# Where the exponential starts inside a QR loop, and how three engines enter the first qkv units

## The chip, the cores and the metric

The program runs on one core of a Trainium2 chip. The time is that of one execution on the device in microseconds (us). The kernel before was timed three times; a profile of one further execution gives the rows shown here. TensorE is called PE in the rows, VectorE DVE, ScalarE ACT, GpSimd POOL and SyncE SP.

## What is computed

Input `x` is 2 batches of 1024 tokens of 288 channels. A rotation is applied first, then a transformer block whose layer norms are modulated by a condition.

```python
U, _ = jnp.linalg.qr(P)                    # P: 288 x 64
R = expm(A)                                # A: 64 x 64 skew matrix per batch, from the condition
z = jnp.einsum('btn,nd->btd', x, U)
z_rot = jnp.einsum('btd,bde->bte', z, R)
x = x + jnp.einsum('btd,nd->btn', z_rot - z, U)
...
ada = jax.nn.silu(c) @ ada_w + ada_b       # shifts, scales and gates
x = x + gate_msa * _attention(_modulate(_layernorm(x), shift_msa, scale_msa), ...)
x = x + gate_mlp * _mlp(_modulate(_layernorm(x), shift_mlp, scale_mlp), ...)
```

Attention is within a token: its 16 heads of 18 channels attend to each other (`nthd,ntkd->nthk`). The MLP is 288 to 1152 to 288 with a GELU.

## The kernel before

Every engine has its own hand-written program; semaphores join them. An engine runs its instructions in the order written, so an instruction that waits holds back all that stands behind it. Three parts matter here.

**The QR loop** (8 to 106 us). `for k in range(LAST)`: each step eliminates one column of a 64 x 64 Gram matrix. In a step PE spreads a row over the partitions (L679 to L691, 64x65 matmuls), DVE takes a reciprocal (L1300), forms a coefficient (L1302), updates the matrix (L1305) and takes a sign (L1269), and ACT takes a root (L1076) and scales a row (L1079). PE fills the time in which it would wait: `unread(out, n)` (L579) issues one or two 128x512 matmuls whose result nobody reads, `filler` issues a piece of other work (L635: a piece of x times P, of four f32 passes; L606: a piece of the condition's transposes), at step `EXP_AT` `skew_matrix()` (L652 to L656) lays out the skew matrix, having waited until 32 small DMAs have landed (`up_in`), and from `EXP_AT + 2` on `exp_step(n)` (L670) does one product of the exponential in each step, 19 in all (3 of a series, 16 squarings). DVE finishes each with `exp_out(n)` (L1277 to L1286). With `EXP_AT` 44 the last product stands in step 64 and its `exp_out(18)` behind the loop, behind the norm factors of Q (L1324 to L1334). The rotation matrices (L731, `rot_psum`) wait for both that and `basis`, which ACT gives at L1090.

**The head of qkv** (116 to 130 us). The 2048 tokens are four chunks of four tiles. Chunk 0 is normalised by DVE (L1387), turned by PE (L884) in two halves (tiles 0 and 2, then tiles 1 and 3), modulated by ACT (L1169, twelve activations) and split into two f16 parts by DVE (L1451, `split_pair(b, h)`). `delta(t)` (L762) makes the rotation's change of tile t on PE, `rotated(t)` (L1428) adds it to X on DVE, `stat` (L1350, L1352) takes its mean and variance. Then PE issues `WARM` = 7 matmuls that nobody reads (L890) and enters the loop over units `gu`.

**The qkv loop.** `qkv(gu)` is 7 matmuls of 288 columns (L862) into one of three banks; a chunk has 12 units (4 tiles times q, k, v). ACT's `high(gu)` (L1140, for v L1132) and then DVE's `low(gu)` (L1473) empty the bank; `qkv(gu)` for gu from 3 on waits for the unit three before it (`qk_low`, or `v_copied` where it is a v). DVE's own order in the first units is: `low(0)`, `stat` of tiles 6 and 7, `norm_var(1)` (L1358), `low(1)`, `norm_scales(1)` (L1366 to L1374), then the sources of chunk 1 (L1387). `TURN_AT[0]` says ahead of which units of chunk 0 the three blocks of chunk 1 are turned (`turn`, L789), cast by ACT (L1121) and split by DVE (L1412). `turn_heads` (L814) turns finished q and k; `delta(8)` to `delta(11)` stand behind units 4 to 7.

Of the kernel before, what the change touches and what calls it, by code (L numbers as in the profile page):

```python
# [13 lines left out]
R = 64  # L14
H, DH = 16, 18
MLP = 4 * D
P = 128
# [14 lines left out]
def build(nc, x, c, pmat, wskew, bskew, qkv_w, qkv_b, proj_w, proj_b, fc1_w, fc1_b, fc2_w, fc2_b, ada_w, ada_b, out):  # L32
    with ExitStack() as ctx:
# [215 lines left out]
        EXP_AT = 44  # L249
# [24 lines left out]
        TURN_AT = ((5, 6, 7), (2, 4, 6), (2, 4, 6), ())  # L274
# [38 lines left out]
        WARM = 7  # L313
# [256 lines left out]
        def _(pe):  # L570
            def clock(out, left, cols):

                pe.matmul(out[:, 0:cols], left, left[:, 0:1].broadcast_to([P, cols]), start=True, stop=True)
# [99 lines left out]
            for k in range(LAST):  # L673
# [19 lines left out]
                if k < R:  # L693
                    out = EXPM if k < EXP_AT else SPREAD[1]
                    unread(out, 1 if k in short or k in thin else 2)
# [175 lines left out]
            for t in range(TPC, TPC + 2):  # L871
                delta(t)
                clock(PIV[1], ident[:, :], 2 * P)
            for h in range(2):
# [11 lines left out]
            for t in range(TPC + 2, 2 * TPC):  # L886
                delta(t)
            pe.wait_ge(fill_done, NFILL)
            for _ in range(WARM):
                pe.matmul(bank[6], WQ[:, 0, 0:P], WQ[:, 0, 0:CH], start=True, stop=True)  # L890
            for gu in range(NSLOT):
                n, m = divmod(gu, NQ)
                if n < NCH:
                    if m in TURN_AT[n]:
                        turn(n + 1, (TURN_AT[n].index(m),))
                    qkv(gu)
                if turn_at(gu):
                    turn_heads(*turn_at(gu))
# [340 lines left out]
        def _(dve):  # L1239
# [52 lines left out]
            for k in range(LAST):  # L1292
                j = k - LAG
                if k <= R:
# [3 lines left out]
                    if k >= LAG:  # L1298
# [6 lines left out]
                    dve.scalar_tensor_tensor(out=GA[at, k + 1:R + k + 1], in0=PIV[k % 2][at, 1:R + 1], scalar=CO[at, k:k + 1],  # L1305
                                             in1=GA[at, k + 1:R + k + 1], op0=ALU.mult, op1=ALU.add).then_inc(new, 1)
# [12 lines left out]
                if -1 <= k - EXP_AT - 2 < NEXP - 1:  # L1319
                    exp_out(k - EXP_AT - 2)  # L1320

            assert LAST - 1 - EXP_AT - 2 >= NEXP - 1
# [12 lines left out]
            exp_out(NEXP - 1)  # L1335
# [122 lines left out]
            split_pair(0, 1)  # L1458
            rotated(TPC + 2, False)
            split_pair(1, 1)  # L1460
            split_pair(2, 1)
            rotated(TPC + 3, False)
            dve.wait_ge(x_rot, TPC + 3)
            stat(0, TPC + 1)
# [12 lines left out]
            for gu in range(NSLOT):  # L1477
# [5 lines left out]
                if gu == 0:  # L1483
                    dve.wait_ge(x_rot, 2 * TPC)
                    stat(0, TPC + 2)
                    stat(0, TPC + 3)
                    norm_var(1)
# [141 lines left out]
```

## Time and profile before

| | us |
|---|---|
| three runs, median (lowest to highest) | 381.06 (379.57 to 381.27) |
| the profiled execution, its own time | 380.86 |
| its span in the profile | 379.0 |
| PE busy in the span | 365.1 (96%) |
| DVE busy | 264.8 (70%) |
| ACT busy | 198.0 (52%) |
| POOL busy | 169.9 (45%) |

PE's share says that little of its time is empty, but a busy PE can be one that issues unread matmuls, or one whose step is paced by DVE. Of the chain of work that ended last, 78% lies on PE, 11% on DVE and 6% on ACT. PE's granted clock is full in all of the 40 slices of the span.

### The profile page before, as it was taken

What the parts mean: (1) busy time and instruction counts of PE and PEld (TensorE: products, weight loads), DVE (VectorE), ACT (ScalarE), POOL (GpSimd) and SP (SyncE); (2) the same over time, 40 slices, a digit from 0 to 9 for tenths busy, and PEclk for the clock granted to TensorE, in tenths of its full rate; (3) what the DMA queues carried; (4) which work ended last, traced back from release to release, by engine and by line L of the source; (5) the groups of instructions that cost most, each with busy time, mean ns of one, the idle gap of its engine ahead of it and who ended that gap; (6) DMA issues with size and microseconds to landing.
All of it is one profiled execution on the core that took longest, in us unless ns stands there. A gap on an engine that the chain in (4) does not pass through costs nothing.

```text
span 379.0 us, 10097 instructions
## 1 busy us (share of the span) xinstructions
PE 365.1 (96%) x3995; PEld 241.3 (64%) x3995; DVE 264.8 (70%) x774; ACT 198.0 (52%) x400; POOL 169.9 (45%) x216
## 2 busy tenths in 40 slices
PE   8999999999997999999999999998999999999996
PEld 3565545566654677778876666786555666665674
DVE  1488897567767888897774445878997775663642
ACT  3236643453327688797678777667753522511100
POOL 5009999998510116766399991156000101100220
PEclk9999999999999999999999999999999999999999
DMA  5999400010000013334142031000000000000011
GB/s 156 278 342 292 137 3 4 1 19 3 2 1 2 16 33 64 69 61 72 46 75 30 2 50 22 2 0 2 0 2 16 17 31 18 16 33 16 18 47 48
DMA packets 11250, 19.35 MB, mean 51 GB/s; under 512 B 4347, under 2 KB 8031, under 8 KB 11076
## 3 DMA queue, kind: packets, MB, share of 16 engines
q1 hardware_dynamic: 7874, 13.96, 12.3%
q0 software_dynamic: 3328, 4.73, 6.7%
q8 instruction: 32, 0.52, 0.6%
q14 instruction: 16, 0.13, 0.1%
HBM read 13.88 MB, written 4.73 MB: 49 GB/s over the span
## 4 chain that ended last, share of the span: by engine, by line
PE 78%; DVE 11%; ACT 6%; issue 3%; ACTq 0%; DVEq 0%
PE psum L1009 14%; PE psum L1025 14%; PE psum L862 10%; PE psum L579 5%; PE psum L936 4%; PE psum L814 3%; PE psum L789 3%; ACT big L1192 2%; PE psum L987 2%; PE psum L679 2%; DVE scratch L1305 2%; PE psum L950 2%; PE psum L919 2%; PE psum L635 2%; DVE big L1264 2%
## 5 line engine op out<-in xcount | busy, mean ns | idle before, releaser
L1009 PE MATMUL psum<-scratch,W 128*128 128x512 f16 (+1 forms) x252 | 57.9, 379 | 0.0
L1025 PE MATMUL psum<-W,big 128*128 128x288 f16 x432 | 55.1, 286 | 0.0
L1233 ACT ACTIVATE big<-psum 128x512 f32<-128x512 f32 x36 | 21.3, 597 | 57.3 <-PE psum L1009 52.3
L567 POOL TENSOR_TENSOR X<-X,scratch 128x288 f32<-128x288 f32 x16 | 13.5, 855 | 83.6 <-DVE big L1580 83.6
L1025 PEld LDWEIGHTS psum<-W,big 128*128 128x128 f16 x432 | 42.2, 98 | 12.9
L862 PE MATMUL psum<-WQ,scratch 128*128 128x288 f16 (+1 forms) x336 | 47.6, 286 | 0.4 <-DVE stage L1473 0.4
L1009 PEld LDWEIGHTS psum<-scratch,W 128*128 128x128 f16 (+1 forms) x252 | 24.7, 98 | 25.6
L862 PEld LDWEIGHTS psum<-WQ,scratch 128*128 128x128 f16 (+1 forms) x336 | 31.3, 98 | 8.4 <-DVE stage L1473 0.7
L1192 ACT ACTIVATE big<-psum 128x1024 f32<-128x1024 f32 x32 | 31.3, 1024 | 7.9 <-PE psum L919 7.8
L1578 DVE TENSOR_SCALAR big<-big 128x512 f16<-128x512 f32 x36 | 15.6, 434 | 26.9 <-ACT big L1233 26.8
L1079 ACT ACTIVATE scratch<-psum,scratch 64x65 f32<-64x65 f32 x63 | 19.5, 309 | 26.6 <-DVE scratch L1305 26.6
L579 PE MATMUL psum<-ident 128*128 128x512 f16 x89 | 32.3, 411 | 0.0
L1121 ACT ACTIVATE scratch<-psum,MOD 128x512 f32<-128x512 f32 (+3 forms) x42 | 30.2, 773 | 3.0 <-PE psum L789 2.7
L429 POOL DMA_DIRECT2D value_rows<-scratch x16 | 10.0, 627 | 46.7 <-ACT scratch L1132 46.7
L439 POOL DMA_DIRECT2D big<-value_rows x48 | 30.3, 646 | 0.4 <-POOL scratch L557 0.3
L1140 ACT ACTIVATE stage<-psum 128x576 f16<-128x576 f32 x32 | 20.8, 650 | 12.5 <-PE psum L862 12.2
L1580 DVE SCALAR_TENSOR_TENSOR big<-big 128x512 f16<-128x512 f32 x36 | 26.3, 732 | 1.2
L1076 ACT ACTIVATE scratch<-scratch 64x1 f32<-64x1 f32 x63 | 12.8, 203 | 26.9 <-DVE scratch L1300 26.2
L562 POOL TENSOR_TENSOR X<-X,big 128x288 f32<-128x288 f32 x16 | 13.0, 825 | 23.6 <-ACT big L1204 23.2
L1531 DVE COPY WQ<-psum 128x512 f32<-128x512 f32 x15 | 9.7, 686 | 18.8 <-PE psum L936 18.8
L1300 DVE RECIPROCAL scratch<-psum 128x1 f32<-128x1 f32 (+1 forms) x65 | 10.9, 167 | 16.9 <-PE psum L691 14.6
L683 PE MATMUL psum<-scratch,ident 64*64 64x65 f32 x128 | 21.6, 251 | 0.9 <-DVE scratch L1305 0.3
(223 smaller groups left out, 784.1 us busy)
## 6 DMA issues: line engine op xcount, KB each, us to landing
X<-in_x_dram SPq DMA_DIRECT2D x4, 576.0 KB, 14.9
value_rows<-scratch POOLq DMA_DIRECT2D x16, 144.0 KB, 3.0
out_dram<-big SPq DMA_DIRECT2D x16, 144.0 KB, 1.7
big<-in_L_cond_W_dram SPq DMA_DIRECT2D x1, 2268.0 KB
big<-in_L_cond_ada_w_dram SPq DMA_DIRECT2D x2, 864.0 KB, 18.1
big<-value_rows POOLq DMA_DIRECT2D x48, 36.0 KB, 2.4
stage<-in_L_cond_fc_w_dram SPq DMA_DIRECT2D x1, 1296.0 KB, 19.1
big<-in_L_cond_fc_w_dram SPq DMA_DIRECT2D x1, 1152.0 KB
```

The costliest lines, as they stand in the source:

```text
L439: pool.dma_start(VGS[w % 6].rearrange("p (g d) -> p g d", d=32)[at:R * (m // 4) + R:4, :, 0:DH], src).then_inc(v_in[w], 16)
L579: pe.matmul(out, ones16[:, 0:P], ones16[:, 1:2].broadcast_to([P, CH]), start=True, stop=True)
L683: pe.matmul(PIV[k % 2][UPPER, 0:R + 1], ident[UPPER, k:k + 1].broadcast_to([R, R]), GA[UPPER, k:R + k + 1], start=True, stop=True).then_in ...
L862: mm = pe.matmul(UB[gu % 3][:, 0:D], HT[0:r, n % 2, a_, P * a:P * a + P], WQ[0:r, w_, D * w:D * w + D], start=(p_ == 0), stop=(p_ == 6))
L1009: mm = pe.matmul(FB[idx % 3], W1[0:r, w_, P * m:P * m + P], HT[0:r, n % 2, a_, :], start=(p_ == 0), stop=(p_ == 6))
L1025: mm = pe.matmul(YB[t % 2][:, 0:D], g[:, a_, f, cols], W2[:, w_, f, :], start=(f == 0 and a_ + w_ == 0), stop=(f == NF - 1 and w_ == 1))
L1079: act.activation(ROWS[LOWER, k % 4, :], PIV[k % 2][UPPER, 0:R + 1], ACT.Copy, scale=RHO[:, k:k + 1]).then_inc(row_ready, 1)
L1121: act.activation(dst, src, ACT.Identity, scale=MOD[0:rows, 2 * l + 1, b, batch:batch + 1], bias=MOD[0:rows, 2 * l, b, batch:batch + 1]).th ...
L1140: act.mul(dst[:, :, 0:2, :] if w else dst[:, :, 0:3:2, :], src.unsqueeze(2).broadcast_to([P, H, 2, DH]), QSCALE / (FINE * FINE)).then_inc( ...
L1192: act.activation(E[:, s_ % 2, :, :], (psum[:, 0:2, :], psum[:, 3:5, :], psum[:, 5:7, :])[score_pair(s_)], ACT.Exp, scale=DH ** -0.5 / (QSC ...
L1233: act.activation(G32[:, idx % 2, :], FB[idx % 3], ACT.Gelu, scale=1.0 / (FINE * FINE)).then_inc(gelu_sb, 1)
L1580: dve.scalar_tensor_tensor(out=GT[c_ % 2][:, 1, m, :], in0=G32[:, idx % 2, :], scalar=FINE, in1=GT[c_ % 2][:, 0, m, :], op0=ALU.mult, op1= ...
```

## The change

Four edits, all in the order of work or in its size:

- `EXP_AT` goes from 44 to 43, so the skew matrix is laid out one step earlier, every product of the exponential moves up one step, and so does every `exp_out`; the last one then stands inside the loop. Step 43 loses its unread matmul. The loop ends one (empty) step earlier, since `LAST` follows from `EXP_AT`.
- The last matrix update of QR (k = 64) takes one column in place of 64.
- The seven unread matmuls ahead of qkv are issued as 3, 2 and 2 between the turns of chunk 0; `delta(6)` goes behind `qkv(0)` and `delta(7)` behind `qkv(1)`; on DVE `split_pair(1, 1)` goes ahead of `rotated(6)` and `stat` of tile 5 behind `low(0)`.
- Chunk 1 is turned ahead of units 6, 7 and 8 in place of 5, 6 and 7, on all three engines.

```diff
-        EXP_AT = 44
+        EXP_AT = 43
...
-        TURN_AT = ((5, 6, 7), (2, 4, 6), (2, 4, 6), ())
+        TURN_AT = ((6, 7, 8), (2, 4, 6), (2, 4, 6), ())
...
-                if k < R:
+                if k < R and k != EXP_AT:
                     out = EXPM if k < EXP_AT else SPREAD[1]
                     unread(out, 1 if k in short or k in thin else 2)
...
+            def warm(n):
+
+                for _ in range(n):
+                    pe.matmul(bank[6], WQ[:, 0, 0:P], WQ[:, 0, 0:CH], start=True, stop=True)
+
...
                     mm.then_inc(tr_ready if h else ahead_turned, 1)
-            for t in range(TPC + 2, 2 * TPC):
-                delta(t)
-            pe.wait_ge(fill_done, NFILL)
-            for _ in range(WARM):
-                pe.matmul(bank[6], WQ[:, 0, 0:P], WQ[:, 0, 0:CH], start=True, stop=True)
+                    if h and b < 2:
+                        warm(2)
+                if h == 0:
+                    pe.wait_ge(fill_done, NFILL)
+                    warm(3)
...
                     qkv(gu)
+                if gu < 2:
+                    delta(TPC + 2 + gu)
...
-                    dve.scalar_tensor_tensor(out=GA[at, k + 1:R + k + 1], in0=PIV[k % 2][at, 1:R + 1], scalar=CO[at, k:k + 1],
-                                             in1=GA[at, k + 1:R + k + 1], op0=ALU.mult, op1=ALU.add).then_inc(new, 1)
+                    live = 1 if k == R else R
+                    dve.scalar_tensor_tensor(out=GA[at, k + 1:k + 1 + live], in0=PIV[k % 2][at, 1:1 + live], scalar=CO[at, k:k + 1],
+                                             in1=GA[at, k + 1:k + 1 + live], op0=ALU.mult, op1=ALU.add).then_inc(new, 1)
...
-                if -1 <= k - EXP_AT - 2 < NEXP - 1:
+                if -1 <= k - EXP_AT - 2 < NEXP:
                     exp_out(k - EXP_AT - 2)
...
             dve.tensor_scalar(V2[UPPER, :], GA[UPPER, R:2 * R], dg[:, 5:6], None, ALU.mult).then_inc(basis, 1)
-            exp_out(NEXP - 1)
...
             split_pair(0, 1)
+            split_pair(1, 1)
             rotated(TPC + 2, False)
-            split_pair(1, 1)
             split_pair(2, 1)
             rotated(TPC + 3, False)
-            dve.wait_ge(x_rot, TPC + 3)
-            stat(0, TPC + 1)
...
                     dve.wait_ge(x_rot, 2 * TPC)
+                    stat(0, TPC + 1)
```

PE in the QR loop of the kernel before, around the skew matrix: the end of step 43 (from L691), step 44 (L679 to the skew matrix, L652 to L656).

```order
L691 MATMUL psum<-scratch 64x65
L579 MATMUL psum<-ident 128x512
L635 MATMUL psum<-big,scratch 64x256 x2
L679 MATMUL psum<-scratch,ident 64x65
L683 MATMUL psum<-scratch,ident 64x65
L689 MATMUL psum<-scratch 64x65
L691 MATMUL psum<-scratch 64x65
L579 MATMUL psum<-ident 128x512
L635 MATMUL psum<-big,scratch 64x256 x2
L652 MATMUL psum<-scratch,ident 128x128
L655 MATMUL psum<-scratch,ident 64x64
L656 MATMUL psum<-scratch 64x64
```

The same place of the changed kernel, from the end of step 43 on; its line numbers are one lower here (L690 is L691 of before, L634 is L635, L651 is L652, L578 is L579).

```order
L690 MATMUL psum<-scratch 64x65
L634 MATMUL psum<-big,scratch 64x256 x2
L651 MATMUL psum<-scratch,ident 128x128
L654 MATMUL psum<-scratch,ident 64x64
L655 MATMUL psum<-scratch 64x64
L654 MATMUL psum<-scratch,ident 64x64
L655 MATMUL psum<-scratch 64x64
L678 MATMUL psum<-scratch,ident 64x65
L682 MATMUL psum<-scratch,ident 64x65
L688 MATMUL psum<-scratch 64x65
L690 MATMUL psum<-scratch 64x65
L578 MATMUL psum<-ident 128x512
```

The skew matrix now follows the filler of step 43, with no unread matmul ahead of it.

PE in the step of the first product of the exponential: before, step 46, where the filler is a piece of the condition's transposes (L606).

```order
L691 MATMUL psum<-scratch 64x65
L579 MATMUL psum<-ident 128x512
L670 MATMUL psum<-scratch 64x64 x4
L606 MATMUL psum<-ident,big 128x128 x2
L679 MATMUL psum<-scratch,ident 64x65
```

In the changed kernel that is step 45, where the filler is a piece of x times P (L634), and the step behind it is as step 46 was.

```order
L690 MATMUL psum<-scratch 64x65
L578 MATMUL psum<-ident 128x512
L669 MATMUL psum<-scratch 64x64 x4
L634 MATMUL psum<-big,scratch 64x256 x2
L678 MATMUL psum<-scratch,ident 64x65
```

One step, 45, now holds both a product and the longer filler, which no step of before did.

PE from the first turns of chunk 0 to the second turn of chunk 1, before. L884 turns chunk 0, L762 is `delta`, L890 the unread matmuls, L862 the qkv units (x35 is five of them), L789 turns chunk 1, L814 turns heads.

```order
L884 MATMUL psum<-ident,scratch 96x128 x2
L884 MATMUL psum<-ident,scratch 128x128 x4
L884 MATMUL psum<-ident,scratch 96x128 x2
L762 MATMUL psum<-big 128x288 x6
L890 MATMUL psum<-WQ 128x512 x7
L862 MATMUL psum<-WQ,scratch 128x288 x35
L762 MATMUL psum<-big 128x288 x3
L789 MATMUL psum<-ident,scratch 128x128 x4
L862 MATMUL psum<-WQ,scratch 128x288 x7
```

The same stretch of the changed kernel (L888 turns chunk 0, L876 are the unread matmuls, L861 the qkv units, L761 `delta`).

```order
L876 MATMUL psum<-WQ 128x512 x3
L888 MATMUL psum<-ident,scratch 128x128 x2
L876 MATMUL psum<-WQ 128x512 x2
L888 MATMUL psum<-ident,scratch 128x128 x2
L876 MATMUL psum<-WQ 128x512 x2
L888 MATMUL psum<-ident,scratch 96x128 x2
L861 MATMUL psum<-WQ,scratch 128x288 x7
L761 MATMUL psum<-big 128x288 x3
L861 MATMUL psum<-WQ,scratch 128x288 x7
L761 MATMUL psum<-big 128x288 x3
L861 MATMUL psum<-WQ,scratch 128x288 x21
L761 MATMUL psum<-big 128x288 x3
```

The first qkv unit now stands directly behind the last turn of chunk 0, and the turn of chunk 1 has left the place between units 4 and 5.

## Rows read from the trace of the kernel before

**Rows 1.** Stretches by time: span of each, busy us (instructions) by engine, granted clock, DMA.
```profile
117.60:122.80 5.20, 3.60 (x20) 1.76 (x21) 3.84 (x12) 5.15 (x12) 0.00 (x0) 1.00 0.02 3
130.00:197.50 67.50, 66.96 (x1073) 53.44 (x1072) 55.31 (x114) 53.09 (x85) 37.58 (x59) 1.00 0.28 56
```

**Rows 2.** Timeline, QR steps 44 and 45: start us, us, engine, line, operation, shape, [idle before].
```profile
75.88 0.39 PE L579 MATMUL psum<-ident 128*128 128x512 f16 x1
76.05 0.17 DVE L1300 RECIPROCAL scratch<-psum 128x1 f32<-128x1 f32 x1 [0.49 <-PE psum L691]
76.20 0.65 PE L635 MATMUL psum<-big,scratch 128*64 128x256 f32 x4
76.78 0.49 PE L652 MATMUL psum<-scratch,ident 128*128 128x128 f32 x2
77.92 0.17 DVE L1300 RECIPROCAL scratch<-psum 128x1 f32<-128x1 f32 x1 [0.94 <-PE psum L691]
```

**Rows 3.** Timeline, QR steps 46 and 47.
```profile
79.34 0.17 DVE L1300 RECIPROCAL scratch<-psum 128x1 f32<-128x1 f32 x1 [0.17 <-PE psum L691]
...
79.87 0.44 PE L606 MATMUL psum<-ident,big 128*128 128x128 f32 x2
...
80.90 0.17 DVE L1300 RECIPROCAL scratch<-psum 128x1 f32<-128x1 f32 x1 [0.30 <-PE psum L691]
```

**Rows 4.** DMA view of the stretch 74.5 to 75.5 us.
```profile
DMA packets 0, 0.00 MB, mean 0 GB/s; under 512 B 0, under 2 KB 0, under 8 KB 0
```

**Rows 5.** Timeline, the end of QR.
```profile
105.77 0.29 DVE L1305 SCALAR_TENSOR_TENSOR scratch<-psum,scratch 64x64 f32<-64x64 f32 x1
...
107.21 0.35 ACT L1090 ACTIVATE scratch<-scratch 64x64 f32<-64x64 f32 x1 [2.01 <-DVE scratch L1331]
...
107.49 0.29 DVE L1286 SCALAR_TENSOR_TENSOR scratch<-scratch,psum 128x128 f32<-128x128 f32 x1
...
107.92 0.33 PE L731 MATMUL psum<-scratch 64*64 64x64 f32 x4 [0.49 <-DVE scratch L1286]
```

**Rows 6.** Timeline, PE and ACT ahead of the first qkv unit.
```profile
117.20 5.55 ACT L1169 ACTIVATE scratch<-psum,MOD 128x256 f32<-128x256 f32 x12 [2.16 <-PE psum L884]
...
120.08 0.42 PE L884 MATMUL psum<-ident,scratch 128*96 128x128 f32 x2 [0.45 <-ACT scratch L1169]
120.44 0.91 PE L762 MATMUL psum<-big 64*128 64x288 f16 x6
...
121.28 1.68 PE L890 MATMUL psum<-WQ 128*128 128x512 f16 x7
...
122.80 3.61 PE L862 MATMUL psum<-WQ,scratch 128*128 128x288 f16 x28
```

**Rows 7.** Timeline, DVE in the first qkv units, and PE's fifth unit.
```profile
123.23 0.46 DVE L1428 TENSOR_TENSOR X<-psum,X 128x288 f32<-128x288 f32 x1
...
124.54 0.46 DVE L1473 SCALAR_TENSOR_TENSOR stage<-psum,stage 128x288 f16<-128x288 f32 x1 [0.27 <-ACT stage L1140]
...
124.92 0.45 DVE L1350 BATCH_NORM_STATS2 BN<-X 128x6 f32<-128x288 f32 x1
...
125.50 0.43 DVE L1350 BATCH_NORM_STATS2 BN<-X 128x6 f32<-128x288 f32 x1
...
126.25 0.45 DVE L1473 SCALAR_TENSOR_TENSOR stage<-psum,stage 128x288 f16<-128x288 f32 x1
...
126.76 1.03 PE L862 MATMUL psum<-WQ,scratch 128*128 128x288 f16 x7 [0.35 <-DVE stage L1473]
```

**Rows 8.** Timeline, the first turn of chunk 1 and the unit behind it.
```profile
128.20 0.65 PE L789 MATMUL psum<-ident,scratch 128*128 128x128 f32 x2
...
128.75 0.75 DVE L1387 TENSOR_SCALAR scratch<-X,MV,ST 128x288 f32<-128x288 f32 x2
...
129.72 1.02 PE L862 MATMUL psum<-WQ,scratch 128*128 128x288 f16 x7
```

**Rows 9.** Timeline, two unread matmuls near the program's start.
```profile
8.44 1.03 PE L579 MATMUL psum<-ident 128*128 128x512 f16 x2
```

More of the change, by code:

```diff
@@ L312, in build @@
         NSLOT = NQ * NCH + 3
-        WARM = 7
         def unit(gu):
@@ L1318, in _ @@
                     dve.tensor_tensor_reduce(DJ, RI[UPPER, 0:R], ident[0:R, 0:R], 0.25, 0.0, ALU.mult, ALU.add, dg[:, 0:1]).then_inc(diag, 1)
-                if -1 <= k - EXP_AT - 2 < NEXP - 1:
+                if -1 <= k - EXP_AT - 2 < NEXP:
                     exp_out(k - EXP_AT - 2)
-            assert LAST - 1 - EXP_AT - 2 >= NEXP - 1
+            assert LAST - 1 - EXP_AT - 2 >= NEXP
             dve.wait_ge(root, 1)
```

## The prediction

> **What bounds the kernel now.** I read the page's busy shares, then stretches by time, then the timeline of the places that the change touches. From 130 us on PE hardly stops: 66.96 of 67.50 us busy up to 197.5 [rows 1], so there a microsecond gained ahead of 130 us stays gained, unless a new wait eats it. Later stages start from what they follow, none from a clock of its own. Ahead of 130 us PE is full by count, but it is not what sets the end. In the QR loop a normal step takes 1.42 us (step 45, from 77.92 to 79.34, [rows 2, 3]), paced by the ring DVE, PE, DVE; PE's unread matmuls and fillers lie in its waits. Two steps are longer: step 44 runs from 76.05 to 77.92, 1.87 us, [rows 2], and step 46 from 79.34 to 80.90, 1.56 us, [rows 3]; in both the next reciprocal waited for L691 of PE, whose work of that step did not fit the ring. In the head of qkv ACT is full (5.15 of 5.20 us, [rows 1]) with its twelve activations up to 122.75 [rows 6], PE waits for it between turns, and then spends 1.68 us on seven unread matmuls, serially.
>
> **Edit 1, the exponential one step earlier.** Four terms.
>
> *The skew step.* Step 44 was 1.87 - 1.42 = 0.45 us too long. Without the unread matmul the filler can start sooner. L579 started at 75.88 and L635 at 76.20 [rows 2], so up to 0.32 us; a 512-column matmul in a train takes 1.68 / 7 = 0.24 us [rows 6], the surer number. I take 0.27. The bounds are 0.24 and the whole excess, 0.45. But PE now reaches the skew matrix in step 43: 76.78 less 1.42 less 0.27 is 75.1 us. The matrix must have landed by then. In 74.5 to 75.5 us no DMA packet moved at all [rows 4], so the last one was over by 74.5, 0.6 us early; no stall, at nothing.
>
> *The first product.* It was in step 46 beside L606 (0.44 us, [rows 3]), and cost 1.56 - 1.42 = 0.14 us. Now it is in step 45 beside L635, 0.65 us [rows 2]: 0.21 us more on the same path, so 0.14 + 0.21 = +0.35 us. Step 46 still holds a product beside L606 and stays 0.14 too long. No step of before has both, so I keep bounds: +0.14 (the longer filler fits) and +0.65 (all of the filler on the path).
>
> *Products 1 to 17* change places with their neighbours in steps of the same contents: nothing.
>
> *The end.* `exp_out(18)`, 0.29 us at 107.49, goes from behind the norm factors into step 63, where `exp_out(17)` stood, so it leaves the tail and nothing comes in. PE's L731 then waits for ACT's L1090 alone, which ended at 107.21 + 0.35 = 107.56. PE started 107.92 - 107.78 = 0.14 us behind the last `exp_out`; with the same hand-off it starts at 107.70: 0.22 us gained.
>
> **Edit 2, one column.** L1305 with 64 columns takes 0.29 us [rows 5]. The nearest one-column work out of PSUM is the reciprocal, 0.17 us [rows 2], but it reads one operand where L1305 reads three. I take 0.07 of the 0.12 us between them; bounds 0 and 0.12. It is on the path to ACT's L1090 through L1269 and the norm factors, so it counts in full. The Trainium skill ("VectorE: DVE Perf Modes", the section on the TRN2 errata) gives a cost of a fixed part and one cycle at 0.96 GHz for each element: 63 elements fewer would be 0.066 us by it, and the sum would be the same to 0.01 us.
>
> QR in sum: -0.27 + 0.35 - 0.22 - 0.07 = **-0.21 us**. Best -0.45 + 0.14 - 0.22 - 0.12 = -0.65, worst -0.24 + 0.65 - 0.22 = +0.19.
>
> **Edit 3, the head.** The seven unread matmuls are worth 1.68 us, and the two deltas stood ahead of the first unit too. Three gaps between turns (0.45 us at the last, [rows 6]) take 3, 2 and 2 of them. So the last turn ends at 120.50 as now, and `qkv(0)` starts there, against 122.80 [rows 6]: 2.3 us earlier. Its operands are there, since the first half's splits on DVE are done by then. That is not the gain, because its readers are not free. ACT has L1169 until 122.75. Before, `qkv(0)` was over at 122.80 + 0.90 = 123.70 and `low(0)` followed at 124.54, so `high(0)` and its hand-offs take 0.84 us; behind ACT's 122.75 that gives 123.6 as the earliest `low(0)`.
>
> DVE decides. Its last `rotated` of the head starts at 123.23 and ends at 123.69 [rows 7]; I take 123.75, as it now waits for `delta(7)` behind `qkv(1)` (120.50 + two units of 3.61 / 4 = 0.90 + two deltas of 0.91 / 2 gives 123.2 for its end, [rows 6]). So `low(0)` starts at 123.75 in place of 124.54. But `stat` of tile 5, which before lay in DVE's wait ahead of `low(0)`, now stands between `low(0)` and `low(1)`. These were 126.25 - 124.54 = 1.71 us apart and a `stat` takes 125.50 - 124.92 = 0.58 us [rows 7], so they become 2.29 us apart: `low(1)` at 126.04, only 0.21 us earlier. PE's unit 3 waits for `low(0)` and unit 4 for `low(1)`; unit 4 starts at 126.52 to 126.55 against 126.76 [rows 7]. Of 2.3 us, **0.21 us** come through: PE stands still for about 0.2 us ahead of unit 3 and 1.3 us ahead of unit 4.
>
> **Edit 4, the turn of chunk 1.** Before, PE turned block 0 ahead of unit 5 and had to wait for the tiles in between. L789 started at 128.20 while DVE was still making them at 128.75, and unit 5 started at 129.72 [rows 8]; two such matmuls alone take 0.42 us, which holds the way through the array once [rows 6], so four in a row need 0.5 to 0.84 us; I take 0.5. So 129.72 - 128.20 - 0.5 = **1.0 us** was lost. Now unit 4 starts at 126.55 and is followed by `delta(8)`, unit 5, the heads' turn and `delta(9)`: two units (1.8), two deltas (0.9) and the heads' turn, so the turn of chunk 1 comes behind 129.5. DVE's last tile is made at 128.75 + 0.75 = 129.50 less 0.2, so it is there. What is late next could be ACT, which now has every cast of chunk 1 a unit later; it was busy for 53.09 of the 67.50 us behind 130 us [rows 1], and the splits are wanted only by unit 12, so I put no stall there. The bound on the other side: the stall moves to a cast or a split, and none of the 1.0 us stays.
>
> Head in sum: -0.21 - 1.0 = -1.21 us; best -1.35 (with DVE's wait of 0.27 us ahead of `low(0)` gone too, [rows 7]), worst -0.1.
>
> **Sum.** -0.21 - 1.21 = -1.42, and I give back 0.1, a choice, for new hand-offs behind PE: -1.3 us. The profiled execution took 380.86 us, 0.2 below the median of the three runs: 380.86 - 1.3 = 379.56, **379.5 us** in round. The bounds added up are -2.0 and +0.1, so 378.9 to 381.0.
>
> **Rivals.**
>
> *A. The saving ends at DVE (15%).* DVE's rows nearly touch each other from 123.23 to 126.70 [rows 7], and its order is fixed. If `rotated` or a split is held by `delta(6)` or `delta(7)` longer than I think, `low(1)` is not earlier, and the 1.0 us shrinks as PE meets late casts. For it: ACT was full up to 122.75, and chunk 1 now comes later. Against: the tiles are made 0.2 us ahead of the turn at least, and unit 12 is far off. It leaves about -0.4: 380.5 us.
>
> *B. More than the sum (17%).* The skew step loses its whole excess, the longer filler costs 0.14, and all of the head's 1.35 stays: -2.0, so 378.9 us. For it: step 44 without its skew matrix would have the longer filler for nothing, as any normal step. Against: step 46 shows that a product leaves no room.
>
> *C. QR becomes longer (8%).* Step 45 pays 0.65 and the skew DMAs land late once in a while. Then QR is +0.2 and the kernel 379.9 to 380.3 us.
>
> *D. Slower: PE's pace falls in the new gap (6%).* The gap of 1.3 us ahead of unit 4 is three times the one at 120.08 [rows 6]. The granted clock is 1.00 (2.4 GHz) in all stretches [rows 1], yet the same two 512-column matmuls took 1.03 us near the start [rows 9] where a train takes 0.24 each [rows 6], so PE can be at half pace. If it fell at the gap, units of 0.90 us would take 1.8; with all of 126.5 to 130 so, +3.5 - 1.4 = +2.1, 383 us. It decides as soon as more than 1.4 us of matmul work runs at half pace. Against: PE stood still for 1.60 of the 5.20 us up to 122.80 [rows 1], and the matmuls in and behind them ran at full pace (0.24 and 0.13 us). The Trainium skill ("TensorE: Matmul & The Clock Gate", the section on HAM oscillation) says that idle gaps in PE let its clock fall back and that bursts behind a wait then start slowly; by this rule taking the matmuls from directly ahead of qkv and leaving a longer gap behind unit 3 speaks against the change, and the sum would be D's. No gap of that length stands in the rows here, so neither is shown.
>
> **How the numbers follow.** My forecast has 54%, with its own range 379.0 to 380.0. About 0.5% (1.9 us) is what a measurement of this kernel can tell from no change. Faster by over 0.5% needs more than 1.9 us: half of B and some of the forecast, where a new measurement of before lies high in its 1.7 us spread: 0.22. Slower by over 0.5% is D and little else: 0.06. The rest, 0.72, is the same. The range takes in B, the sum's bounds and A and C: 378.5 to 380.9.
>
> **What would show it.** In the changed profile: the reciprocals of steps 43 and 44 about 1.6 us apart and those of 45 and 46 about 1.77; no L1286-like instruction behind the norm factors, and L731's counterpart near 107.7; the first unit at about 120.3 us; PE idle for 1.3 us ahead of unit 4; the first turn of chunk 1 without a wait for DVE. I am wrong if a split or a cast stalls PE between 130 and 141 us, if the skew matrix waits for its DMAs, or if a unit behind the gap takes 1.8 us.

## The result and the profile after

The changed kernel took **377.58 us** in the median of 16 executions, the kernel before 380.72 us in the same session: a ratio of 0.9925 with an interval of 0.9904 to 0.9946, so 2.9 us less. The prediction was 379.5 us with a range of 378.5 to 380.9, most of its chance on no measurable change; the time lies below the range. The gain is twice the sum of the four edits. Medians are of all executions, ratios and the counts of clock drops of those that nothing disturbed; in the traced executions of e2, f1, f4 and g1 PE ran at half pace for tens of microseconds of the QR loop, so of these traces only the start and the head of qkv are read.

The profiled execution of the changed kernel took 378.10 us, its span is 376.4.

Stretches by time, changed kernel, those of [rows 1] moved to where the work now stands, with the gap ahead of the fifth unit between them (span, busy us and instructions of PE, PEld, DVE, ACT, POOL, then the granted clock and DMA):

```profile
115.90:121.10 5.20, 5.11 (x32) 2.55 (x30) 3.84 (x12) 5.20 (x13) 0.00 (x0) 1.00 0.00 0
123.50:124.80 1.30, 0.06 (x2) 0.05 (x2) 1.22 (x6) 0.43 (x3) 0.00 (x0) 1.00 0.00 0
128.30:195.80 67.50, 66.28 (x1076) 53.08 (x1077) 56.10 (x113) 53.56 (x85) 38.44 (x61) 1.00 0.30 58
```

PE is now full while ACT works on chunk 0 (3.60 us before, [rows 1]), and it still hardly stops behind 128 us.

DVE's reciprocals of steps 43 to 49, changed kernel, which answer to [rows 2, 3], and the end of QR, which answers to [rows 5]:

```profile
73.11 0.17 DVE L1306 RECIPROCAL scratch<-psum 128x1 f32<-128x1 f32 x1 [0.49 <-PE psum L690]
74.65 0.17 DVE L1306 RECIPROCAL scratch<-psum 128x1 f32<-128x1 f32 x1 [0.62 <-PE psum L690]
76.07 0.17 DVE L1306 RECIPROCAL scratch<-psum 128x1 f32<-128x1 f32 x1 [0.17 <-PE psum L690]
77.84 0.17 DVE L1306 RECIPROCAL scratch<-psum 128x1 f32<-128x1 f32 x1 [0.51 <-PE psum L690]
79.39 0.17 DVE L1306 RECIPROCAL scratch<-psum 128x1 f32<-128x1 f32 x1 [0.30 <-PE psum L690]
81.18 0.17 DVE L1306 RECIPROCAL scratch<-psum 128x1 f32<-128x1 f32 x1 [0.53 <-PE psum L690]
82.60 0.17 DVE L1306 RECIPROCAL scratch<-psum 128x1 f32<-128x1 f32 x1 [0.17 <-PE psum L690]
...
104.46 0.23 DVE L1312 SCALAR_TENSOR_TENSOR scratch<-psum,scratch 64x1 f32<-64x1 f32 x1
...
106.23 0.33 PE L730 MATMUL psum<-scratch 64*64 64x64 f32 x4 [0.81 <-ACT scratch L1096]
```

The steps take 1.54, 1.42, 1.77, 1.55, 1.79 and 1.42 us. The update of one column (L1312) takes 0.23 us, where 64 columns took 0.29 ([rows 5]). The rotation (L730) waits for ACT alone.

PE and DVE in the head of qkv, changed kernel; these answer to [rows 6, 7, 8]:

```profile
115.08 0.82 PE L888 MATMUL psum<-ident,scratch 128*128 128x128 f32 x6
...
115.74 0.81 PE L876 MATMUL psum<-WQ 128*128 128x512 f16 x3
...
118.64 1.02 PE L861 MATMUL psum<-WQ,scratch 128*128 128x288 f16 x7
...
121.98 0.45 DVE L1477 SCALAR_TENSOR_TENSOR stage<-psum,stage 128x288 f16<-128x288 f32 x1
...
124.25 0.45 DVE L1477 SCALAR_TENSOR_TENSOR stage<-psum,stage 128x288 f16<-128x288 f32 x1
...
124.75 1.03 PE L861 MATMUL psum<-WQ,scratch 128*128 128x288 f16 x7 [1.24 <-DVE stage L1477]
...
126.19 1.03 PE L861 MATMUL psum<-WQ,scratch 128*128 128x288 f16 x7
...
128.07 0.66 PE L788 MATMUL psum<-ident,scratch 128*128 128x128 f32 x4
...
137.86 1.02 PE L861 MATMUL psum<-WQ,scratch 128*128 128x288 f16 x7
```

The head is nearly as forecast, only 1.7 us earlier: `low(1)` 2.27 us behind `low(0)` (forecast 2.29), PE idle for 1.24 us ahead of unit 4 (1.3), and a turn of chunk 1 that waits for nothing. The 0.2 us of idle time forecast ahead of unit 3 did not come. The measure of the head in what follows is the time from the first turn of chunk 0 to the 13th unit, the first one of chunk 1. The changed kernel takes 22.78 us for it (115.08 to 137.86). The kernel before takes 24.03, between these two rows of its trace:

```profile
116.78 0.82 PE L884 MATMUL psum<-ident,scratch 128*128 128x128 f32 x6
...
140.81 1.02 PE L862 MATMUL psum<-WQ,scratch 128*128 128x288 f16 x7
```

Where, then, do the two profiled executions differ? At their very start, ahead of any edit. Reciprocals of steps 1, 2 and 6; first the kernel before:

```profile
9.99 0.16 DVE L1300 RECIPROCAL scratch<-psum 64x1 f32<-64x1 f32 x1 [0.73 <-PE psum L683]
11.82 0.17 DVE L1300 RECIPROCAL scratch<-psum 128x1 f32<-128x1 f32 x1 [1.12 <-PE psum L691]
...
18.95 0.17 DVE L1300 RECIPROCAL scratch<-psum 128x1 f32<-128x1 f32 x1 [0.63 <-PE psum L691]
```

and the changed one:

```profile
9.99 0.16 DVE L1306 RECIPROCAL scratch<-psum 64x1 f32<-64x1 f32 x1 [0.73 <-PE psum L682]
11.41 0.17 DVE L1306 RECIPROCAL scratch<-psum 128x1 f32<-128x1 f32 x1 [0.71 <-PE psum L690]
...
17.40 0.17 DVE L1306 RECIPROCAL scratch<-psum 128x1 f32<-128x1 f32 x1 [0.63 <-PE psum L690]
```

The code is the same up to there, and 1.55 us lie between them. In all traces of this study the reciprocal of step 6 starts between 15.3 and 19.0 us, whatever the kernel. The difference goes with PE's pace: pairs of unread matmuls take 1.03 us as in [rows 9] while it is slow, 0.61 us when it is not. So two single traces can't be subtracted as a whole; below, stretches are compared that begin behind step 6, and totals only by many executions.

### The profile page after: what moved, and what is told of

It is laid out like the page before. It is cut to its first block, busy times and chain, and to the rows that moved or that the text cites. A ratio compares the mean times of both kernels' runs of the same rounds, so it can differ in the third digit from the quotient of the medians.

```text
span 376.4 us, 10095 instructions
## 1 busy us (share of the span) xinstructions
PE 362.6 (96%) x3994; PEld 239.8 (64%) x3994; DVE 264.6 (70%) x774; ACT 197.7 (53%) x400; POOL 169.6 (45%) x216
## 4 chain that ended last, share of the span: by engine, by line
PE 75%; DVE 14%; ACT 7%; issue 4%; DVEq 0%; ACTq 0%
PE psum L1015 14%; PE psum L1031 14%; PE psum L861 8%; PE psum L942 4%; PE psum L578 4%; PE psum L813 3%; PE psum L788 3%; ACT big L1198 2%; PE psum L993 2%; DVE scratch L1312 2%; PE psum L956 2%; PE psum L925 2%; PE psum L634 2%; DVE big L1270 2%; PE psum L678 2%
## 5 line engine op out<-in xcount | busy, mean ns | idle before, releaser
L861 PE MATMUL psum<-WQ,scratch 128*128 128x288 f16 (+1 forms) x336 | 48.0, 287 | 1.2 <-DVE stage L1477 1.2
L861 PEld LDWEIGHTS psum<-WQ,scratch 128*128 128x128 f16 (+1 forms) x336 | 31.0, 98 | 9.7 <-DVE stage L1477 1.8
L578 PE MATMUL psum<-ident 128*128 128x512 f16 x88 | 30.7, 396 | 0.0
```

Of the source, the lines that this page charges most:

```text
L578: pe.matmul(out, ones16[:, 0:P], ones16[:, 1:2].broadcast_to([P, CH]), start=True, stop=True)
L861: mm = pe.matmul(UB[gu % 3][:, 0:D], HT[0:r, n % 2, a_, P * a:P * a + P], WQ[0:r, w_, D * w:D * w + D], start=(p_ == 0), stop=(p_ == 6))
```

## The experiments

| kernel | executions counted | of these, mean granted clock 0.995 or less | ratio to before (interval) |
|---|---|---|---|
| before, the four later sessions | 73 | 63 | 1 |
| changed, first session and e1 | 19 | 2 | 0.9925 (0.9904 to 0.9946); e1 0.9921 (0.9894 to 0.9948) |
| e2 QR alone | 7 | 5 | 0.9980 (0.9959 to 1.0000) |
| e3 head alone | 5 | 0 | 0.9924 (0.9900 to 0.9948) |
| e4 changed, turn at 5 | 10 | 5 | 0.9974 (0.9948 to 0.9999) |
| f2 before, unread added in gaps | 9 | 1 | 0.9985 (0.9958 to 1.0011) |
| f3 changed, no unread in head | 6 | 3 | 0.9939 (0.9913 to 0.9965) |
| f4 `low(1)` first, turn at 6 | 6 | 2 | 0.9936 (0.9912 to 0.9960) |
| g3 before, turn at 6 | 6 | 5 | 0.9976 (0.9950 to 1.0001) |
| g4 `low(1)` first, turn at 7 | 4 | 0 | 0.9929 (0.9902 to 0.9955) |
| h1 e4 with the gap filled | 10 | 0 | 0.9942 (0.9920 to 0.9964) |
| h2 changed, gap filled | 5 | 1 | 0.9930 (0.9900 to 0.9959) |
| h3 before, unread moved to gaps | 11 | 1 | 0.9959 (0.9932 to 0.9986) |

The third column is what led to the cause. A mean of 0.995 says that PE's clock fell to half for some microseconds, not where (0.5% of 376 us is 1.9 us, which is lost in 3.8 us at half the clock); the place is read from a trace. Such a fall is called a drop below. The five traces with 0.995 have it in the head of qkv four times (g2, g3, f3, e4) and once in QR (e1, at 45 us).

**e1, the changed kernel again.**

> The changed kernel once more, beside fresh runs of before. In the profiles of before and after TensorE ran its 512-column pair at half pace until about 15 us in the one and until about 10 us in the other, which put 1.54 us between them ahead of anything that was edited; behind it the edits gave 1.14 us. Theory start (that difference is a matter of the execution, not of the change): over five rounds the ratio is 0.997, some 1.1 us, and this profile may show either start. Rival edits (the change gives more than its own profile shows): the ratio stays at 0.9925, some 2.9 us, with executions of 376 us that before never reaches.

Median 377.61 us. Its step 6 starts at 15.42 us, two microseconds ahead of the first trace of the same kernel, so the start varies with the execution and is no gain of the change. But the ratio stayed at 0.9921, where this theory expected 0.997: the start does not explain the missing 1.5 us. This trace also has a drop, in the QR loop from about 45.2 to 48.7 us; from step 6 to the rotation it takes 90.25 us, 1.42 more than the first trace.

**e2, the QR edits alone.**

```diff
-        EXP_AT = 44
+        EXP_AT = 43
...
-                if k < R:
+                if k < R and k != EXP_AT:
```

with the one column and the moved `exp_out`; the head as before.

> Only the QR edits (exponential at step 43, no unread matmul there, last update one column). Theory start: steps 44 to 48 add 0.2 us, the end gives back 0.37 to 0.4, so L731 starts 0.15 to 0.2 us earlier than before for the same start of the clock, and the time is before's within 0.1%. Rival edits: this part holds part of the missing 1.5 us and the ratio is 0.996 or lower.

Median 380.22 us, ratio 0.9980: between nothing and 1.6 us. The clock dropped in 5 of 7, as in before. QR's own part is read better from traces: from step 6 to the rotation the traces of kernels with the old QR (before, e3, f2, g2, g3, h3) take 88.97 to 89.04 us, those with the new one (changed, f3, g4, h1, h2) 88.80 to 88.83. That is 0.2 us.

**e3, the head's edits alone** (changed, with QR as before).

> Only the edits of the head and of the turn of chunk 1; QR as before. Theory start: 1.0 to 1.3 us behind 141 us against the start of qkv's head, ratio 0.997. Rival edits: the missing 1.5 us are here, and the ratio is 0.993 or lower.

Median 377.00 us, ratio 0.9924: the head holds practically the whole gain. Yet from the first turn to the 13th unit its trace takes 22.79 us, 1.24 less than [rows 6] and the rows behind them gave for before, while the ratio stands for 2.9 us. No execution of e3 had a drop.

**e4, the turn of chunk 1 back at units 5, 6 and 7.**

```diff
-        TURN_AT = ((6, 7, 8), (2, 4, 6), (2, 4, 6), ())
+        TURN_AT = ((5, 6, 7), (2, 4, 6), (2, 4, 6), ())
```

> The changed kernel with chunk 1 turned ahead of units 5, 6 and 7 again. My sum gave this edit 1.0 of the 1.2 us of the head: then the time is 1.0 us over the changed kernel's, and its first turn of chunk 1 waits for DVE for about 1 us. Rival (the head's new order alone gives it): it is within 0.3 us of the changed kernel.

Ratio 0.9974: two thirds of the gain are gone. PE in its trace, and the stretch at the low clock:

```profile
125.91 0.81 PE L788 MATMUL psum<-ident,scratch 128*128 128x128 f32 x2 [0.37 <-DVE scratch L1393]
126.52 1.89 PE L861 MATMUL psum<-WQ,scratch 128*128 128x288 f16 x7
```

```profile
125.40:129.00 3.60, 3.23 (x18) 2.20 (x17) 2.51 (x7) 1.86 (x3) 0.00 (x0) 0.53 0.16 41
```

A unit of 1.03 us took 1.89, at a granted clock of 0.53, which is the lower level of 1.2 GHz in nearly all of the stretch. This was the first sight of a drop in the head, and it led to a new theory: **before usually loses time to such a drop, and the change mostly takes it away.** The rival was that the order of work alone gives 2.9 us.

**f1, g1 and g2, the kernel before, traced again.**

> The kernel before, unchanged, for a trace of its usual execution. New theory (the clock): most executions of before have one drop of PE's granted clock to half in the head of qkv, between 116 and 125 us, among the gaps between the turns and the seven unread matmuls behind them; the drop lasts some microseconds and makes units or unread matmuls there take double, about 1.5 us in all against the execution profiled first, in which the clock stayed full. The mean granted clock of the span is then 0.990 to 0.995 and the time 379.5 to 381. Rival (work order only): the clock is full through the head in this trace as well, and the gain beyond my sum comes from a wait that the order of work removes.

> The kernel before, unchanged, once more for a trace of its usual execution. The clock theory: with a mean granted clock of 0.990 to 0.995, PE is at half pace for a few microseconds in the head of qkv, behind the gaps between the turns, and the stretch from the first turn of chunk 0 to the 13th unit takes 25.5 us in place of 24.0. Rival (work order only): 24.0 us also in such an execution, and the low clock lies where nothing is lost, at another place.

> The same kernel and the same expectation as in g1, a second execution, since one execution in five of before has no drop.

f1 took 397.18 us and g1 396.80, with QR loops as said above. Their heads are those of the trace profiled first: 24.02 and 24.03 us, with a granted clock of 1.00 and PE busy for 2.05 and 2.04 of 3.65 us between the turns. In them the clock theory's expectation of a drop did not come true. g2, 379.71 us, has the mean clock that most executions of before have, 0.995. PE from the first turn of chunk 0 to the 13th unit, and two stretches by time:

```profile
113.70 0.82 PE L884 MATMUL psum<-ident,scratch 128*128 128x128 f32 x6
...
117.00 0.42 PE L884 MATMUL psum<-ident,scratch 128*96 128x128 f32 x2 [0.46 <-ACT scratch L1169]
117.35 1.18 PE L762 MATMUL psum<-big 64*128 64x288 f16 x6
118.47 3.05 PE L890 MATMUL psum<-WQ 128*128 128x512 f16 x7
121.35 3.61 PE L862 MATMUL psum<-WQ,scratch 128*128 128x288 f16 x28
...
139.36 1.02 PE L862 MATMUL psum<-WQ,scratch 128*128 128x288 f16 x7
```

```profile
113.70:117.35 3.65, 2.04 (x13) 1.14 (x12) 3.35 (x11) 3.23 (x8) 0.00 (x0) 1.00 0.00 0
...
118.47:121.35 2.88, 2.88 (x9) 1.01 (x8) 2.05 (x6) 1.18 (x3) 0.00 (x0) 0.52 0.00 0
```

The two deltas take 1.18 us and the seven unread matmuls 3.05, where [rows 6] have 0.91 and 1.68, at a granted clock of 0.52. PE had been busy for 2.04 of the 3.65 us ahead of it. The first turn to the 13th unit takes 25.66 us (113.70 to 139.36) against 24.03: the drop costs **1.63 us**, and all of it is on the path, since the seven stand serially ahead of the first unit: from that unit to the 13th both traces take 18.01 us.

**f2, before with unread matmuls added to the gaps.**

```diff
+                    if h and b < 2:
+                        warm(2)
+                if h == 0:
+                    pe.wait_ge(fill_done, NFILL)
+                    warm(3)
```

`WARM` = 7 stays as well.

> The kernel before, with 3, 2 and 2 extra unread matmuls in the gaps between the turns of chunk 0, and everything else kept (the seven ahead of qkv too). The clock theory: nothing on the path changes, but PE's clock no longer falls in the head, so the mean granted clock is 0.999 in nearly all executions, and the kernel gains 1 to 1.5 us on before: ratio 0.996 to 0.997. Rival (work order only): no gain, ratio 1.000, and the clocks as before (0.990 to 0.995).

The drops nearly went: 1 of 9 executions. The ratio missed its range: 0.9985, with an interval that allows the expected 0.996 and nothing at all. Four of its nine executions were at 380.70 to 381.21 us with a clock of 0.999; the one that was traced (381.21) has the latest start seen, step 6 at 18.98 us. Before shows that group too: 9 of its 73 executions, at 380.76 to 381.15 us with a clock of 0.999, and the execution profiled first (380.86 us, 1.000) is like them. Such executions have no drop to lose, so what f2 can gain, it gains in the others: these took 377.91 to 379.25 us. That the group is larger in f2 (4 of 9) is taken for chance; no run tests it. The group also hides the drop's price in the times of before itself: its ten executions without a drop took 380.57 us in the mean, more than the 379.75 of the 63 with one, since nine of the ten are of this group. The tenth took 377.86.

**h3, the same matmuls moved instead of added.**

```diff
-        WARM = 7
+        WARM = 0
```

on top of f2: the seven stand in the gaps only, all else is as before.

> The kernel before with its seven unread matmuls moved into the gaps between the turns as 3, 2 and 2, and nothing else: both deltas stay ahead of the first unit, DVE's order and the turn of chunk 1 stay. Order of work alone: the first unit starts 1.7 us earlier, but DVE's order from its last rotation add to low(1) is as before, so at most 0.3 us of it comes through, ratio 0.999. The clock theory adds: no drop behind the turns in most executions, another 1.5 us where before had it, ratio 0.995 to 0.996, most executions at 0.999 or 1.0.

1 of 11 executions had a drop, and the ratio is 0.9959 (1.6 us), as the clock theory had it. PE in its trace, and the stretch of the turns by time:

```profile
117.99 2.76 PE L862 MATMUL psum<-WQ,scratch 128*128 128x288 f16 x21
121.38 1.03 PE L862 MATMUL psum<-WQ,scratch 128*128 128x288 f16 x7 [0.63 <-DVE stage L1483]
123.09 1.03 PE L862 MATMUL psum<-WQ,scratch 128*128 128x288 f16 x7 [0.68 <-DVE stage L1483]
```

```profile
113.50:117.15 3.65, 3.56 (x20) 1.74 (x19) 3.34 (x11) 3.23 (x8) 0.00 (x0) 1.00 0.00 0
```

The first unit starts 4.49 us behind the first turn in place of 6.02, but units 3 and 4 wait for DVE, and from first turn to 13th unit it takes 23.64 us: 0.39 us are left of the 1.68. So of h3's gain (1.6 us, 0.5 to 2.6 by the interval) the order of work explains a quarter; PE busy for 3.56 of 3.65 us in place of 2.04, and with it the clock, explains the rest: (63/73 - 1/11) x 1.63 = 1.26 us, an estimate.

**f3, the changed kernel without its seven unread matmuls.**

```diff
-                for _ in range(n):
+                for _ in range(0 * n):
```

> The changed kernel with its seven unread matmuls of the head left out, nothing else changed. The clock theory: PE is emptier between the turns, its clock falls to half in the head or in the first units, the mean granted clock goes to 0.990 to 0.995 and the kernel takes 1 to 2 us longer than the changed one, 378.7 to 379.7 (ratio to before about 0.996). Rival (work order only): the unread matmuls lie in gaps and nobody waits for them, so leaving them out changes nothing: 377.6, ratio 0.992.

The total did not come as the theory expected: 377.61 us, where it had 378.7 to 379.7, and a ratio of 0.9939, whose interval holds both its 0.996 and the rival's 0.992. A drop showed in 3 of 6 executions, against 2 of 19 of the changed kernel. The trace says more; PE's first units, and a stretch by time:

```profile
116.85 1.29 PE L861 MATMUL psum<-WQ,scratch 128*128 128x288 f16 x7
118.07 0.90 PE L761 MATMUL psum<-big 64*128 64x288 f16 x3
118.90 1.86 PE L861 MATMUL psum<-WQ,scratch 128*128 128x288 f16 x7
```

```profile
118.90:120.70 1.80, 1.80 (x9) 0.90 (x8) 0.87 (x2) 0.89 (x2) 0.00 (x0) 0.50 0.00 0
```

The drop is back at the same place, and now it strikes units. From first turn to 13th unit it takes 24.30 us against 22.78: 1.52 us. Nobody waits for an unread matmul, and still leaving them out cost that in this trace.

**g3, the turn of chunk 1 alone** (before, `TURN_AT` = (6, 7, 8)).

> The kernel before with chunk 1 turned ahead of units 6, 7 and 8 alone; the unread matmuls stay ahead of qkv and the gaps between the turns stay empty. My sum gives 1.0 us for it: the stretch from the first turn of chunk 0 to the 13th unit shrinks from 24.03 to about 23.0 us where the clock is full. The clock theory adds that the drop stays: most executions at 0.995, and a ratio of 0.997 to before, against 0.992 of the whole head edit. Rival (the drop comes from the turn of chunk 1 at unit 5): executions at 0.999 and a ratio of 0.993.

The drop stayed (5 of 6). PE ahead of units 4 and 5:

```profile
126.91 1.03 PE L862 MATMUL psum<-WQ,scratch 128*128 128x288 f16 x7 [0.36 <-DVE stage L1473]
127.88 0.54 PE L762 MATMUL psum<-big 64*128 64x288 f16 x3
```

Unit 5 followed 1.44 us behind unit 4, not 2.96 as in [rows 7, 8]; from first turn to 13th unit it is 24.73 us, against 25.66 of g2, which has the same drop: the turn is worth 0.93 us.

**h1, e4 with four unread matmuls ahead of unit 4**, and **h2**, the same in the changed kernel.

```diff
+                    if gu == 4:
+                        pe.wait_ge(cast_done, 3)
+                        for _ in range(4):
+                            pe.matmul(bank[0], WQ[:, 0, 0:P], WQ[:, 0, 0:CH], start=True, stop=True)
```

> The kernel of e4 (changed, with the turn of chunk 1 back at units 5 to 7) with four unread matmuls in the gap of 1.24 us ahead of unit 4. In e4's trace the granted clock was half from 125.4 to 129 us, right behind that gap and the waits of the turn ahead of unit 5, and 6 of 10 executions showed a drop. Theory (the gap ahead of unit 4 gives the drop): nearly all executions go to 0.999 and the median falls by 0.5 to 1 us against e4, ratio 0.994 to 0.995. Rival (the drop comes from the gaps between the turns or the waits of the turn ahead of unit 5, not from that gap): half of the executions still show 0.995 and the ratio stays 0.997.

> The changed kernel with four unread matmuls in the gap of 1.24 us ahead of unit 4 (about 0.96 us of work, inside the gap). Both theories: no cost on the path, ratio 0.992 as the changed kernel; with the clock theory the few executions with a drop (2 of 19 so far) go too, which is too little to be seen in the median.

h1: no drop in 10 executions (e4: 5 of 10, one fewer than its expectation counted), ratio 0.9942 against 0.9974, with intervals that overlap. PE in its trace:

```profile
124.83 1.03 PE L901 MATMUL psum<-WQ 128*128 128x512 f16 x4
126.22 1.03 PE L861 MATMUL psum<-WQ,scratch 128*128 128x288 f16 x7 [0.37 <-DVE stage L1481]
```

Its turn at unit 5 still waits 0.37 us for DVE, and no drop comes of it. From first turn to 13th unit: 23.73 us, so the turn is worth 0.95 (to 22.78) and the rest of the head's edit 0.30 (from 24.03). h2: 22.79 us and ratio 0.9930; no cost and no gain. One of its 5 executions still had a drop, which no trace shows.

**f4 and g4, an attempt at the gap itself.** On DVE `low(1)` goes ahead of the three `stat`, the norm scales and sources of chunk 1 come two and one units later, and so does ACT's root, by one unit; g4 also turns chunk 1 ahead of units 7, 8 and 9.

```diff
-                if gu == 0:
+                if gu == 1:
                     dve.wait_ge(x_rot, 2 * TPC)
                     stat(0, TPC + 1)
...
-                if gu == 1:
+                if gu == 3:
                     norm_scales(1)
-                if gu in (2, 3):
-                    source(1, 0, (range(0, 2), range(2, 4))[gu - 2])
+                if gu in (3, 4):
+                    source(1, 0, (range(0, 2), range(2, 4))[gu - 3])
```

> The changed kernel, with low(1) put ahead of the statistics of tiles 5 to 7 on DVE, norm_scales and the sources of chunk 1 one or two units later, ACT's root one unit later; turns still at units 6, 7 and 8. If the 1.24 us in which PE stands still ahead of unit 4 is only DVE's order, it goes and unit 4 starts at about 123.6 in place of 124.75; the sources of chunk 1 are then late for the turn ahead of unit 6, where up to 1.2 us of stall come back. Expected 376.6 to 377.6, ratio 0.990 to 0.992. If the gap was also what decides the clock, fewer executions than with the changed kernel show a drop.

> The kernel of f4 (low(1) ahead of the statistics) with chunk 1 turned ahead of units 7, 8 and 9. In f4 the gap of 1.24 us ahead of unit 4 went, but 0.96 us of waits for the sources came back in three places ahead of the turn, and the stretch from the first turn to the 13th unit took 23.16 us against 22.78 of the changed kernel. One unit later the sources are ready: about 22.0 us, 0.8 less than the changed kernel, 376.8 us in the median and a ratio of 0.990, if the clock stays full. Rival (the split of chunk 1 is then late for unit 12): a stall there of 0.5 us or more, and no gain over the changed kernel, 0.992.

The gap ahead of unit 4 went in both, and came back behind it. PE in f4, then in g4:

```profile
144.19 0.57 PE L788 MATMUL psum<-ident,scratch 128*128 128x128 f32 x2 [0.38 <-DVE scratch L1393]
145.13 0.67 PE L788 MATMUL psum<-ident,scratch 128*128 128x128 f32 x2 [0.37 <-DVE scratch L1393]
```

```profile
128.14 0.54 PE L761 MATMUL psum<-big 64*128 64x288 f16 x3 [0.95 <-DVE X L1434]
...
133.60 0.64 PE L788 MATMUL psum<-ident,scratch 128*96 128x128 f32 x4 [0.66 <-ACT scratch L1127]
```

From first turn to 13th unit f4 takes 23.16 us and g4 23.70, both longer than 22.78; my expectation of 22.0 for g4 was wrong by 1.7, and both ratios (0.9936 and 0.9929) missed theirs. The waits now lie where DVE is nearly full (8.55 of 9.00 us from 125 to 134 us in g4), so DVE is probably what is short; the 0.66 us behind ACT is not explained by it, and no run tries a shorter DVE. Neither beats the changed kernel, and no kernel of this study does clear of noise.

## Why the prediction was wrong

**The edits themselves came out as summed, by misses that cancel.** By its steps:

| step | forecast | measured |
|---|---|---|
| skew step (1.87 us) | -0.27 | 1.54: -0.33 |
| step 45 with product and longer filler | +0.35 | 1.77: +0.35 |
| products 1 to 17 | 0 | +0.19 |
| `exp_out` out of the tail, one column | -0.29 | -0.37 |
| QR in sum | -0.21 | -0.17 by these two traces, -0.2 over all |
| head up to unit 4 | -0.21 | -0.30 (24.03 to 23.73, h1) |
| turn of chunk 1 | -1.0 | -0.93 (g3), -0.95 (h1) |
| in sum | -1.42 | -1.42 |

That the sums agree to 0.01 us is luck; the 0.1 us that the forecast gave back for hand-offs was not needed. The row "products 1 to 17" was wrong: the kernel before has a step of 1.60 us from 82.32 to 83.92, and the changed one has 1.79 at its counterpart, 79.39 to 81.18. The traces of f3, g4, h1 and h2 have the same longer step (1.77 to 1.78 us), those of e3, g2 and h3 the shorter (1.62), so it belongs to the edit; which wait makes it was not tried. DVE in before, the two reciprocals:

```profile
82.32 0.17 DVE L1300 RECIPROCAL scratch<-psum 128x1 f32<-128x1 f32 x1 [0.16 <-PE psum L691]
...
83.92 0.17 DVE L1300 RECIPROCAL scratch<-psum 128x1 f32<-128x1 f32 x1 [0.16 <-PE psum L691]
```

On the other side the tail gave 0.37: from step 64 to the rotation 2.61 us before (105.31 to 107.92), 2.24 now (103.99 to 106.23).

**The step that failed is the clock.** The prediction wrote that "the granted clock is 1.00 (2.4 GHz) in all stretches", and let the clock in only as rival D, where the change would make it fall in its new gap. It took the one profiled execution for the usual one, and it is a rare one: 63 of 73 executions of before had a drop. So the gain has a second part that no row of that trace could show. Before loses 1.63 us in 63 of 73, the changed kernel in 2 of 19: (0.86 - 0.11) x 1.63 = 1.2 us, an estimate that takes each drop of 0.995 for one like g2's (e1's lies in QR and cost 1.42). With 1.4 from the edits that is 2.6 us, inside the interval of the measured 2.9 (2.1 to 3.7). The single executions fit: the slowest four of the changed kernel (379.30 to 379.50 us, no drop) lie 1.4 us below before's group without a drop (380.76 to 381.15), which is the edits' sum alone. That these four are the ones with the latest start is argued from their time; none of them was traced. I did see the warning: the two 512-column matmuls at 1.03 us in [rows 9] showed that PE can be at half pace, and the gaps between the turns (1.60 us of standing still in 5.20) were called evidence against D because nothing slow followed them in that one trace.

That the profiled time (380.86 us) was close to the median misled me further. Against g2 it has a start that is 3.15 us longer (step 6 at 18.95 and 15.80 us) and lacks the drop's 1.63, so half of the one is hidden by the other.

**Rival D had the right mechanism and the wrong sign.** The Trainium skill ("TensorE: Matmul & The Clock Gate", the section on HAM oscillation) says that idle gaps let the clock fall back. g2 agrees in direction: half pace from about 117.8 to 121.3 us, behind a stretch in which PE was busy for 2.04 of 3.65 us. The trace profiled first, f1 and g1 have the same stretch and no drop behind it, so the gaps make a drop possible and not certain. I applied the rule only to the gap that the change makes, not to the three gaps that before already had and that the change fills. In the new gap of 1.24 us the changed kernel's clock stayed, and h1 against e4 (0 of 10, 5 of 10) speaks for this gap not being harmless where the old turn stands behind it. Rivals A and C did not come: the skew matrix started at 73.51 us without a wait. B named 378.9 us for a larger yield of the same edits; of its parts the skew step gave 0.06 us more than forecast, the longer filler cost its 0.35. B's own bound was also added up too small: with DVE's 0.27 us gone the head's best is 1.21 + 0.27 = 1.48 us, not 1.35.

Shown: the drop's place and price in before (g2, and g3 with the same place), that filling the gaps alone takes it away in nearly all executions (h3, f2), and that emptying them brings it back (f3). Open: what decides, with the same gaps, whether an execution drops. Of before's four traces one has a drop in the head (g2) and three have none: the one profiled first, which started late (step 6 at 18.95 us), and f1 and g1, which started early (15.70 and 15.33) but came to the head some 19 us later than g2, after their slow QR loops. So it is neither the gaps alone nor a late start alone. Open too is the exact share of the drop in the changed kernel, with 19 executions.

## What to carry to other kernels

Read the granted clock of every execution, not only of the profiled one; where most lie below it, the profile shows a rare execution, and its missing microseconds stand in no row. Unread matmuls can pay where PE would be idle while it waits for another engine: here they mostly kept the clock up. Placed serially ahead of work they took 1.68 us, and 3.05 with the clock down; moving them away gained only 0.39 us by the order alone (h3), since DVE then held the units. Before an empty stretch is blamed on an order of work, add up the busy time of the engine that is waited for: here DVE had little to spare, and two new orders only moved the wait.

## What the runs showed of the hardware

- The start of the program differs by up to 3.7 us between executions of the same instructions (step 6 at 15.3 to 19.0 us). Pairs of 512-column matmuls take 1.03 or 0.61 us in it; PE's granted clock is listed as 1.00 there in the stretches of all three traces that were looked at, so at the start the durations tell the pace and the clock column doesn't. The Trainium skill ("TensorE: Matmul & The Clock Gate", the section on what is actually happening) says that the number of slow matmuls at a kernel's start differs from run to run; the traces agree: of two executions of the changed kernel one has its first pair at 1.04 us and step 6 at 17.40, the other (e1) all pairs at 0.61 us and step 6 at 15.42.
- A drop in the head lasted about 3.4 us in e4's trace and in g2's, and drops cost 1.63 us (g2), 1.52 (f3) and 1.08 (e4, 24.81 against h1's 23.73), and 1.42 in the QR loop (e1): the price depends on what stands in it.
- PE busy for 2.04 or 2.05 of 3.65 us was followed by a granted clock of about 0.5 in g2 and g3, and by 1.00 in the trace of before profiled first, in f1 and in g1. Busy for 3.55 or 3.56 us there, in e3, f2, h1 and h3, the clock stayed at 1.00 in the stretch and in the units right behind it. Matmuls of 512 columns went from 0.24 to 0.44 us each, a unit from 1.03 to 1.86.
